# Graph network on one core: norms ahead of the order checks, edge loads in shares, scatter sums cleared per superblock

## The edit

In the prologue SyncE loads the first four superblocks of x, then the edge lists, then the attributes and the other superblocks of x. The two shifted edge lists, before in four loads of 127, 1, 79 and 49 rows, are loaded in seven shares of 112, 15, 1, 64, 15, 48 and 1 rows. VectorE runs the norms first, then the checks, then the argmax; TensorE's product for the checks moves behind its part of the norms. The root weight and the bias columns get a semaphore of their own, so that the norms do not wait for all weights. The release of the row numbers of pass one moves ahead of the argmax. The scatter sums are cleared by SyncE inside pass three, one superblock of all four copies at a time, and GpSimd waits for all of these before pass six.

```diff
+        shares = [(next_i, 0, 112, 1, 0), (next_i, 112, P - 1, 113, 0), (next_i, P - 1, P, 0, 1),
+                  (later_i, 0, 64, MARG + 1, 0), (later_i, 64, P - MARG - 1, MARG + 65, 0),
+                  (later_i, P - MARG - 1, P - 1, 0, 1), (later_i, P - 1, P, MARG, 1)]
...
         def _(sp):
-            sp.dma_start(dst_i[:], d["dst"]).then_inc(edges_in, 16)
-            sp.dma_start(first_i[:], d["dst"][0:1, :].broadcast_to([P, ntiles])).then_inc(edges_in, 16)
-            sp.dma_start(quad_i, d["first"]).then_inc(edges_in, 16)
-            sp.wait_ge(ends_made, 2)
-            sp.dma_start(next_i[0:P - 1, :], d["dst"][1:P, :]).then_inc(edges_in, 16)
-            sp.dma_start(next_i[P - 1:P, 0:ntiles - 1], d["dst"][0:1, 1:ntiles]).then_inc(edges_in, 16)
-            sp.dma_start(later_i[0:P - MARG - 1, :], d["dst"][MARG + 1:P, :]).then_inc(edges_in, 16)
-            sp.dma_start(later_i[P - MARG - 1:P, 0:ntiles - 1], d["dst"][0:MARG + 1, 1:ntiles]).then_inc(edges_in, 16)
+            def load_edges():
+
+                sp.dma_start(dst_i[:], d["dst"]).then_inc(edges_in, 16)
+                sp.dma_start(first_i[:], d["dst"][0:1, :].broadcast_to([P, ntiles])).then_inc(edges_in, 16)
+                sp.dma_start(quad_i, d["first"]).then_inc(edges_in, 16)
+                sp.wait_ge(ends_made, 2)
+                for to, a, b, at, t in shares:
+                    sp.dma_start(to[a:b, 0:ntiles - t], d["dst"][at:at + b - a, t:ntiles]).then_inc(edges_in, 16)
...
                 sp.dma_start(x_early[f % XIN], d_x[:, f]).then_inc(e_x_in[f % XIN], 16)
                 if f == min(XIN, nsb) - 1:
+                    load_edges()
                     for c in range(min(2, n_attr)):
                         load_attr(c)
...
+            def clear_sums(f):
+
+                for agg in agg_dram:
+                    sp.dma_start(agg[0:nacc].rearrange("(s j p) c -> p s j c", j=4, p=P)[:, bass.ds(f, 1)].rearrange("p s j c -> p (s j) c"),
+                                 zeros[:, :].unsqueeze(1).broadcast_to([P, 4, P])).then_inc(zeroed, 16)
+
             def flow_out(k, f, t):
 
+                if k == 3:
+                    clear_sums(f)
                 if has_x(DENSE[k]):
                     flow_load(k, f, t)
...
                 if PASSES[k + 1] == FILTER:
-                    pool.wait_ge(zeroed, 16 * COPIES)
+                    pool.wait_ge(zeroed, units(reps) * (16 * COPIES))
+                    settle(pool)
...
         def _(act):
-            for dst, name in ([(src_i, "src")] + [(W[n], n) for n, _ in WEIGHTS]
-                              + [(wfilt1, "wfilt1"), (cols, "cols")] + [(bias_row[n], n) for n in ROWS]):
+            for dst, name in ((W[DENSE[0]["root"]], DENSE[0]["root"]), (cols, "cols")):
+                act.dma_start(dst[:], d[name]).then_inc(root_in, 16)
+            for dst, name in ([(src_i, "src")] + [(W[n], n) for n, _ in WEIGHTS if n != DENSE[0]["root"]]
+                              + [(wfilt1, "wfilt1")] + [(bias_row[n], n) for n in ROWS]):
                 act.dma_start(dst[:], d[name]).then_inc(loaded, 16)
...
-            act.wait_ge(loaded, 16 * n_loads)
+            act.wait_ge(root_in, 32)
...
-                if pn == 3:
-                    for agg in agg_dram:
-                        act.dma_start(agg[0:nsb * 4 * P].rearrange("(r p) c -> p r c", p=P),
-                                      zeros[:, :].unsqueeze(1).broadcast_to([P, nsb * 4, P])).then_inc(zeroed, 16)
...
         def _(pe):
             pe.wait_ge(made, 13)
-            pe.wait_ge(bad_ready, 1)
-            pe.matmul(ps[7][:, 0:1], ones[:], reps_f[:, 3:4], start=True, stop=True).then_inc(bad_sum, 1)
...
-            pe.wait_ge(loaded, 16 * n_loads)
+            pe.wait_ge(root_in, 32)
             for f in range(nsb + 1):
                 if f < nsb:
                     early_turn(f)
                 if f >= 1:
                     early_root(f - 1)
+            pe.wait_ge(bad_ready, 1)
+            pe.matmul(ps[7][:, 0:1], ones[:], reps_f[:, 3:4], start=True, stop=True).then_inc(bad_sum, 1)
...
         def _(dve):
+            for f in range(nsb + 1):
+                if f < nsb:
+                    early_stats(f)
+                if f >= 1:
+                    early_scales(f - 1)
+
             bad, found = reps_f[:, 0:1], reps_f[:, 1:2]
...
-            dve.wait_ge(edges_in, 16 * 7)
+            dve.wait_ge(edges_in, 16 * (3 + len(shares)))
...
-            for f in range(nsb + 1):
-                if f < nsb:
-                    early_stats(f)
-                if f >= 1:
-                    early_scales(f - 1)
+            dve.sem_inc(rows_ready, 1)
...
             dve.wait_ge(loaded, 16 * n_loads)
-            dve.sem_inc(rows_ready, 1)
             reps = reps_of(dve)
```

More of the change, by code:

```diff
@@ L322, in build @@
         edges_in = sem("edges_in")
+        root_in = sem("root_in")
         ends_made = sem("ends_made")
@@ L450, in build @@
         settled = sem("settled")
-        n_loads = 1 + len(WEIGHTS) + 2 + len(ROWS)
+        n_loads = 1 + len(WEIGHTS) + len(ROWS)
         def reps_of(e):
@@ L1084, in _ @@
                     early_root(f - 3)
+            reps = reps_of(act)
             act.wait_ge(iota_made, 1)
             act.activation(ps[7][:, 0:P], iota[:], ACT.Copy).then_inc(iota_ready, 1)
-            reps = reps_of(act)
+            act.wait_ge(loaded, 16 * n_loads)
             def softplus_terms(src, bias, a, b, sig, before):
@@ L1460, in _ @@
             pe.wait_ge(typeT_ready, n_attr)
+            pe.wait_ge(loaded, 16 * n_loads)
             reps = reps_of(pe)
@@ L1816, in _, with early_stats, early_scales @@
             step(dve.tensor_scalar(rev[:], iota[:, 0:NREL], -1.0, float(NREL), ALU.mult, ALU.add))
+            def early_stats(f):
+                b = f % 2
+                dve.wait_ge(e_x_in[f % XIN], 16 * (f // XIN + 1))
+                for j in range(4):
+                    dve.bn_stats(st[:, j, :], x_early[f % XIN][:, j, :]).then_inc(e_step, 1)
+                dve.wait_ge(e_step, f * 9 + 4 - (f > 0))
+                for j in range(4):
+                    dve.bn_aggr(mv_early[b][:, j, :], st[:, j, :]).then_inc(e_step, 1)
+                if f >= 2:
+                    dve.wait_ge(e_h, f - 1)
+                dve.wait_ge(e_step, f * 9 + 8 - (f > 0))
+                dve.tensor_scalar(nrm_early[b][:, :, 0], mv_early[b][:, :, 1], EPS, None, ALU.add).then_inc(e_var, 1)
+            def early_scales(f):
+                b = f % 2
+                dve.wait_ge(e_sd, f + 1)
+                dve.reciprocal(nrm_early[b][:, :, 2], nrm_early[b][:, :, 1]).then_inc(e_step, 1)
+                dve.wait_ge(e_step, f * 9 + (17 if f < nsb - 1 else 9))
+                dve.scalar_tensor_tensor(out=nrm_early[b][:, :, 3], in0=mv_early[b][:, :, 0], scalar=-1.0,
+                                         in1=nrm_early[b][:, :, 2], op0=ALU.mult, op1=ALU.mult).then_inc(e_nrm, 1)
+            for f in range(nsb + 1):
[3 more added lines that the diff above has]
+                    early_scales(f - 1)
             bad, found = reps_f[:, 0:1], reps_f[:, 1:2]
```

## What the kernel has to compute

```python
h = jnp.maximum(_layernorm(x, axis=-1), 0.0)
x = x + _L0_gnn_ref(h, ...)   # edge_type = argmax(edge_attr_42[:, 16:26]); two relational convolutions
h = jnp.maximum(_layernorm(x, axis=-1), 0.0)
x = x + _L1_gnn_ref(h, ...)   # hr[edge_type_3, src] * edge_weight, summed by dst, relu
h = jnp.maximum(_layernorm(x, axis=-1), 0.0)
x = x + _L2_gnn_ref(h, ...)   # two SAGE convolutions, batch norm, a dense layer
h = jnp.maximum(_layernorm(x, axis=-1), 0.0)
x = x + _L3_gnn_ref(h, ...)   # filters from edge_attr_20; h[src] * filter, scatter-added by dst
```

## Where the time went without the edit

| what | value |
|---|---|
| time, median of three runs | 14565.15 us |
| the profiled execution: its time, its span | 14570.56 us, 14568.8 us |
| POOL (GpSimd) busy | 10684.2 us, 73% of the span |
| PE (TensorE) busy | 8339.4 us, 57% |
| DVE (VectorE) busy | 7212.7 us, 50% |
| ACT (ScalarE) busy | 3806.2 us, 26% |
| the chain that ended last | POOL 47%, issue 20%, DMA 11% |
| the four clears of the scatter sums | 6400.0 KB each |

### Profiler output for the unedited kernel

How to read it: one execution, slowest core, us unless ns; L and a number is a source line. 1 busy time by engine, 2 the same in 40 slices (tenths; PEclk the granted TensorE clock), 3 DMA queues, 4 the chain that set the end, 5 groups by cost and what they waited for, 6 DMA issues and landing times.

```text
span 14568.8 us, 190448 instructions
## 1 busy us (share of the span) xinstructions
PE 8339.4 (57%) x36632; PEld 6717.0 (46%) x36633; DVE 7212.7 (50%) x27393; ACT 3806.2 (26%) x8759; POOL 10684.2 (73%) x10038
## 2 busy tenths in 40 slices
PE   2666666666664444444444444444445887888877
PEld 2555554555553333333333333333334666666654
DVE  6555555555554455554333334555555444444443
ACT  3555553222221000000000000000002555555552
POOL 2777776777775777776777777777776888888882
PEclk7666666777776555555555555555556777777777
DMA  4444443333335333332222223333334777777765
GB/s 132 115 114 116 117 116 92 92 99 99 99 99 149 87 92 92 92 92 72 55 55 56 55 55 78 103 103 103 104 104 98 125 124 125 124 125 124 124 120 127
DMA packets 1183974, 1477.22 MB, mean 101 GB/s; under 512 B 220849, under 2 KB 771016, under 8 KB 1183536
## 3 DMA queue, kind: packets, MB, share of 16 engines
q0 software_dynamic: 508272, 662.29, 23.9%
q1 hardware_dynamic: 562012, 653.76, 15.8%
q10 hardware_dynamic: 113364, 158.18, 3.8%
HBM read 1258.26 MB, written 220.99 MB: 102 GB/s over the span
## 4 chain that ended last, share of the span: by engine, by line
POOL 47%; issue 20%; DMA 11%; PE 2%; DVE 1%; POOLq 1%; ACTq 1%; ACT 1%; SPq 0%; DVEq 0%
POOL scratch L1027 21%; POOL rows L1027 21%; DMA agg_dram<-scratch,sum_row 11%; POOL agg_dram L1013 5%; PE ps L1730 0%; PE ps L1729 0%; ACTq L1178 0%; PE ps L1755 0%; POOLq L531 0%; DMA rows<-table_dram,row_st 0%; PE ps L1736 0%; PE ps L1577 0%; DMA scratch<-table_dram,row_st 0%; ACTq L1243 0%; PE ps L1532 0%
## 5 line engine op out<-in xcount | busy, mean ns | idle before, releaser
L1027 POOL DMA_INDIRECT rows<-table_dram,row_st x4160 | 4008.3, 964 | 1585.8 <-issue 1263.5
L1027 POOL DMA_INDIRECT scratch<-table_dram,row_st x4160 | 4002.2, 962 | 1286.0 <-issue 1256.9
L1013 POOL DMA_INDIRECT agg_dram<-scratch,sum_row x1664 | 2642.4, 1588 | 530.7 <-issue 379.5
L1577 PE MATMUL ps<-tab_s,rows 128*128 128x128 f32 x4992 | 1243.6, 429 | 1881.6 <-DMA rows<-table_dram,row_st 1783.0
L1577 PE MATMUL ps<-scratch 128*128 128x128 f32 x4992 | 1248.0, 430 | 1816.3 <-DMA scratch<-table_dram,row_st 1747.1
L1577 PEld LDWEIGHTS ps<-tab_s,rows 128*128 128x128 f32 x4992 | 1081.4, 320 | 2040.9 <-issue 1241.8
L1577 PEld LDWEIGHTS ps<-scratch 128*128 128x128 f32 x4992 | 1085.8, 321 | 2003.5 <-issue 1372.5
L2239 DVE TENSOR_TENSOR acc<-ps,acc 128x128 f32 x1248 | 364.5, 292 | 2958.6 <-PE ps L1577 2823.9
L2081 DVE SCALAR_TENSOR_TENSOR equal<-scratch,key_st,ones 128x224 bf16<-128x224 f32 (+1 forms) x3328 | 1312.9, 450 | 521.5 <-DMA scratch<-key_dram 257.2
L1590 PE MATMUL ps<-scratch,wrel 128*128 128x120 f32 x4240 | 1037.0, 399 | 52.7 <-DVE acc L2146 52.0
L2160 DVE TENSOR_TENSOR scratch<-ps,scratch 128x500 f32 x832 | 564.8, 679 | 988.2 <-PE ps L1615 803.4
(11 more groups left out here) (263 smaller groups left out, 13375.8 us busy)
## 6 DMA issues: line engine op xcount, KB each, us to landing
scratch<-in_src_row SPq DMA_DIRECT2D x832, 256.0 KB
scratch<-key_dram SPq DMA_DIRECT2D x416, 304.0 KB
scratch<-dst_dram ACTq DMA_DIRECT2D x416, 304.0 KB
scratch<-in_dst_row SPq DMA_DIRECT2D x416, 256.0 KB, 3.8
rows<-table_dram,row_st POOLq DMA_INDIRECT x4160
scratch<-table_dram,row_st POOLq DMA_INDIRECT x4160
scratch<-table_dram SPq DMA_DIRECT2D x416, 64.0 KB
agg_dram<-scratch,sum_row POOLq DMA_INDIRECT x1664
```

The source lines that it names most:

```text
L1013: pool.indirect_dma_start(agg_dram[j], bass.IndirectOffsetOnAxis(ap=sum_row[:, QUAD * q + j:QUAD * q + j + 1], axis=0), sums[:, q, j * P:( ...
L1027: pool.indirect_dma_start(row_banks[bank][:, u, :], None, table_dram[k], bass.IndirectOffsetOnAxis(ap=row_st[:, bank, u:u + 1], axis=0)).t ...
L1577: mm = pe.matmul(ps[bank][:, q * P:(q + 1) * P], rows[:, u, :], hot[:, u, :], start=u % QUAD == 0, stop=u % QUAD == QUAD - 1)
```

## On the chip

The kernel now needs 0.64% less time.

The changed kernel takes 14474.49 us (median of four runs, 14469.33 to 14482.0) against 14569.36 us before: a ratio of 0.9936 with a 95% interval of 0.9923 to 0.9948, or 94.9 us less. Busy times barely moved (GpSimd 10684.2 to 10696.5 us, VectorE 7212.7 to 7204.9 us): waits went, not work.

The account below looks back on a forecast made before the run. The prediction took VectorE's chain to bound the prologue and GpSimd's gathers, waiting for ScalarE's staging, to set pass three's pace. 58 + 46 - 5 = 99 us less gave 14466 us, range 14442 to 14495.

Parts of the forecast that it names:

- The total: Whole kernel: 58 + 46 - 5 = 99 us less, so 14466 us; faster by over 0.2% given 0.95.
- The forecast's parts were 58, 46 and 5: Prologue gains 58 us, start of pass three gains 46, the last superblock's x load after that pass gives 5 back.
- What bounds the prologue: Prologue: VectorE is the chain, idling 64.82 us until the last edge load, then checks, norms and argmax.
- That the new order, norms while the edges load, fills that wait: Prologue: with x first and loads cut into shares, norms start at about 8.4 us, where the idle began.
- The stall of the norms: Prologue: norms take 69.2 us and may stall up to 14 us after the fourth x load; they end at 78 to 92.
- The prologue's term of 58 us: Prologue: argmax ends at 193 to 207 us, 51 to 65 us earlier; 58 us entered the sum.
- The start of pass three: Pass three: without the clears ScalarE stages row numbers at about 4627 us instead of 4673, a gain of 46 us.
- That the clears, still 26 MB, would not slow the gathers: Pass three: clears of 1 MB per superblock, 3 us each, should be absorbed by gathers starting one bank ahead.
- The cost at the end of pass three: After pass three: the last superblock's x load queues behind its clear, 5 us back.
- the early release of the row numbers: Prologue: release before the argmax lets the first gather run early, but its group waits for key counts; counted as nothing.

## Review

### Why the time fell within the range, and which steps missed

The measured outcome, 14569.36 to 14474.49 us, has two causes of about equal size, and the runs took each away alone. The first is that the two shifted edge lists no longer load at the pace of about one DMA engine: with the old pieces of 127, 1, 79 and 49 rows and all the rest of the change kept, the kernel took 14516.89 us, and pass one got going at 300.94 us, as late as before the change (299.04) and not at 250.20. The second is that ScalarE no longer issues the big clears ahead of the row numbers: with these put back, the kernel took 14517.2 us, and the first gather of pass three started at 4622.23 us and not at 4571.18.

**The total** was forecast as 14466 us, 99 us below the time before; measured were 94.9 us. The parts in the profile are 48.8 (prologue) and 50.9 (start of pass three), less 1.7 (end of pass three), 98.0 together, of which some is lost again later in the run. The forecast's parts were 58, 46 and 5: the first was 9.2 too high, the second 4.9 too low, the third 3.3 too high, so the misses offset each other, and that the sum came so near is in part luck.

**What bounds the prologue** was right: VectorE ran checks, norms and argmax in a row behind a wait of 64.82 us for edge loads, and taking the wait away moved pass one.

**That the new order, norms while the edges load, fills that wait** was the step that failed. The forecast put the gain down to this order and the cut loads together. With the loads kept cut and the checks first again the kernel took 14465.85 us (14462.76 to 14477.84) against 14474.49, and the argmax started at 123.35 us, ahead of the 125.66 of the changed order. There the edges had landed at 23.67 us, behind a wait of 15.25, and checks and norms took 30.3 and 69.4 us; with the norms first the waits came to 20.7 us, inside the norms. So the order only moves the wait, and cutting the loads is what shortened it. With the new order and the old pieces it moved to the fifth superblock of x behind the same slow loads (58.66 us).

**The stall of the norms** was forecast as at most 14 us, for a fifth x load queued behind edge and attribute loads. The norms took 87.0 us in place of 69.2, so 17.8 longer; two waits, of 10.41 and 10.30 us, account for it. The sum had left ScalarE out: in the first wait VectorE waited for ScalarE's first square root, and ScalarE was issuing weight loads until about 20 us. The second, for x, goes back to ScalarE in part as well: SyncE issued that load only at 23.77 us, after waiting 13.8 us for ScalarE to free the buffer. How much an earlier start of ScalarE would win, no run shows; the attribute loads in front, issued from 9.14 us on, took about 25 us to land. The norms thus ended at 95.3 us where 78 to 92 was said, and the argmax at 210.9 where 193 to 207 was said. The prologue's term of 58 us measured 48.8.

**Why the old pieces were slow.** In the kernel before, while VectorE waited (window: stretch, length, busy by engine with counts, TensorE clock, DMA share, GB/s):

```profile
35.00:40.00 5.00, 0.00 (x0) 0.00 (x0) 0.00 (x0) 0.00 (x0) 0.00 (x0) 1.00 0.06 26
```

A share of 0.06 of 16 DMA engines is about one engine, at 26 GB/s. The pieces of 127 and 79 rows are 825.5 and 513.5 KB, 1.37 MB together, and at that rate take some 53 us, an estimate that accounts for most of the 64.82 us that VectorE waited; other loads ran in that time too. With seven pieces, the two large ones of 113 and 67 rows and not of 112 and 64, the kernel took 14509.67 us and the wait was 53.30 us. So cutting alone hardly helps. The Trainium skill's page DMA: Bandwidth & Descriptors, section Why a DMA increments its semaphore by 16 and not by 1, says that a load runs on the largest number of engines up to 16 that divides its row count; by that, 127, 79, 113 and 67 rows get one engine and 112 and 64 rows get 16. The trace agrees in the share of about one engine and in the loss with 113 and 67 rows; no view here shows the engines one by one.

**The start of pass three** was forecast to gain 46 us once ScalarE no longer issues the clears, and gained 50.9. The reason given was right and the size slightly low. That the clears, still 26 MB, would not slow the gathers held more widely than was said: issued by SyncE in the same single burst, they left the kernel at 14468.52 us, with GpSimd starting 17 gathers in 20 us while the DMA engines moved 342 GB/s. So the spreading was not what gained; the engine that issues was. The Trainium skill's page DMA: Bandwidth & Descriptors, section Issuing engines are not separate DMA queues, says that DMAs run on the same 16 DMA engines whichever engine started them, and that starting them on several engines at once saves only the time it takes to start them, usually small beside the DMA itself. The trace agrees that this time was all there was to gain, the burst moving at 348 GB/s from ScalarE and at 342 to 352 from SyncE; but it was not small here: 56.61 us of ScalarE, where 26.2 MB at 348 GB/s take 75 us (an estimate from these figures).

**The cost at the end of pass three** was put at 5 us for an x load behind its superblock's clear, and is 1.7 us: the boundary to pass four was 48.75 us idle before the change and is 50.46 now. The other runs bear this out: 50.9 to 51.2 us with spread clears, 48.5 with a burst from either engine.

**What stays open:** in the profiled execution the lead falls from 102.6 us at pass four to 88.8 at the end, mostly in pass six, whose scatters take 3158.8 us from the first to the last start, against 3148.4 before. The three other runs that clear the sums in the same way (checks first, old pieces, 113 and 67 rows) have 3148.5 to 3151.3 there, so neither the change's clears nor its new wait explain it. The profiled execution was the slowest of its four, runs of one kernel can lie 20 us apart, and it was not followed further. Two parts of the change were taken away in no run: that the norms wait for two of ScalarE's loads only, and the early release of the row numbers, which was counted as nothing. With it the first gather of all starts at 127.12 us in place of 259.38, but the second group's follow the end of the argmax by 39.3 us where it was 41.0, so hardly anything came of it there.

### What to carry to other kernels

Read an early wait by what the DMA engines do in it: a share of 0.06 at 26 GB/s was here a load that runs on about one engine of 16, and what helped was to change its row counts (112 and 64 in place of 127 and 79); neither reordering the work behind it (58.66 us of wait) nor cutting it into pieces of 113 and 67 rows (53.30 us) took much off the wait of 64.82 us. Look at how long each engine is held in issuing loads and stores, above all one that computes: a large store belongs on an engine that nobody waits for, and once it is there it may not matter whether it is spread. When several tasks of one engine stand in a chain behind a single wait, only the wait can be won.

### What the runs showed that I had not expected

Issuing is not free when much is queued: ScalarE was held 56.61 us by four clears of 6400 KB and until about 20 us by weight loads at the start, and SyncE 74.60 us by the same clears. A full set of DMA engines hardly disturbed the gathers: under 342 to 352 GB/s a gather still took GpSimd 0.95 us to start, and the first rows reached TensorE about 5 us later than without the burst. The old pieces also held up a load queued after them, as the 58.66 us wait for x showed, although between 65 and 70 us the DMA engines together were at a share of 0.06.
